# Moving the fill of the second key segment to ScalarE and re-ordering the queue writes of the key and query parts

### What does this kernel compute?

```python
h = _layernorm(x) * (1 + ca) + sa
Q, K, V = heads(h @ Wq.T + bq), heads(h @ Wk.T + bk), heads(h @ Wv.T + bv)
scores = einsum('bhqd,bhkd->bhqk', Q, K) * scale
c2p = take_along_axis(einsum('bhqd,shd->bhqs', Q, pos_key) * scale, clip(rel + 64, 0, 127))
p2c = take_along_axis(einsum('bhkd,shd->bhks', K, pos_query) * scale, clip(-rel + 64, 0, 127))
scores = scores + c2p + swapaxes(p2c, -1, -2)
x = x + ga * ((softmax(scores) @ V) @ Wo.T + bo)
h = _layernorm(x) * (1 + cb) + sb
x = x + gb * (shared_expert(h) + sum over top-2 experts(h))
```

### What was edited?

VectorE's one operation of 128x768 bf16 for each stack becomes two operations of 128x384 on ScalarE, in two successive slots. The scores of a pair then wait for their own piece. The parts are written in three steps behind the `stage` writes of slots 6 (parts 0 and 1) and 7 (part 2), the ends behind those of slots 7 (end 0) and 8 (ends 1 and 2), each as soon as GpSimd has that piece; the first stack of a batch is read one slot later. GpSimd's work is the same, with other semaphores.

```diff
-            def parts_to_dram(n):
-                for g in range(QG * n - RING, QG * n):
-                    sp.wait_ge(stacked[g % RING], stack_count(g))
-                sp.wait_ge(qk_parts, n + 1)
-                for i in range(3):
-                    write_q_parts(sp, i)
-                    write_k_parts(sp, i)
-
-            def ends_to_dram(n):
-                sp.wait_ge(e_parts, n + 1)
-                for i in range(3):
-                    write_q_ends(sp, i)
-                    write_k_ends(sp, i)
+            def parts_to_dram(n, i):
+                if i == 0:
+                    for g in range(QG * n - RING, QG * n):
+                        sp.wait_ge(stacked[g % RING], stack_count(g))
+                if i < 2:
+                    sp.wait_ge(qk_piece, 2 * (n - 1) + i + 1)
+                else:
+                    sp.wait_ge(qk_parts, n + 1)
+                write_q_parts(sp, i)
+                write_k_parts(sp, i)
+
+            def ends_to_dram(n, i):
+                if i < 2:
+                    sp.wait_ge(e_piece, 2 * (n - 1) + i + 1)
+                else:
+                    sp.wait_ge(e_parts, n + 1)
+                write_q_ends(sp, i)
+                write_k_ends(sp, i)
...
-                if hp == 8 and 0 < n < B:
-                    ends_to_dram(n)
                 for kr, side in raws_at(u):
                     for a in range(2):
                         write_skewed(2 * kr + a, side)
+                if hp == 6 and 0 < n < B:
+                    parts_to_dram(n, 0)
+                    parts_to_dram(n, 1)
                 if hp == 7 and 0 < n < B:
-                    parts_to_dram(n)
+                    parts_to_dram(n, 2)
+                    ends_to_dram(n, 0)
+                if hp == 8 and 0 < n < B:
+                    ends_to_dram(n, 1)
+                    ends_to_dram(n, 2)
...
-                if u == 4:
+                if u == 2:
                     later_loads()
-                if (u + 9) % QG == 0 and 2 <= (u + 9) // QG < NG:
-                    stack((u + 9) // QG)
+                for g in range(2, NG):
+                    if u == QG * g - (8 if g % QG == 0 else 9):
+                        stack(g)
...
-                pe.wait_ge(k_whole, heads[0] // QG + 1)
+                pe.wait_ge(k_whole, k + 1)
...
+            def fill_keys(g, a):
+                k = 2 * (g % RING) + a
+                act.wait_ge(stacked[g % RING], stack_count(g))
+                act.activation(k_rows[:, k, T:2 * KW], k_rows[:, k, 0:2 * KW - T], ACT.Identity,
+                               scale=fixed_sb[:, 6:7], bias=fixed_sb[:, 7:8]).then_inc(k_whole, 1)
...
+                    if half == 1 and u % QG < 2 and 0 <= u // QG + 1 < NG:
+                        fill_keys(u // QG + 1, u % QG)
...
-            def fill_keys(g):
-                g0 = 2 * (g % RING)
-                dve.wait_ge(stacked[g % RING], stack_count(g))
-                dve.tensor_scalar(k_rows[:, g0:g0 + 2, T:2 * KW], k_rows[:, g0:g0 + 2, 0:2 * KW - T],
-                                  fixed_sb[:, 6:7], fixed_sb[:, 7:8], ALU.mult, ALU.add).then_inc(k_whole, 1)
...
-                        if u % QG == 0 and 0 <= u // QG + 1 < NG:
-                            fill_keys(u // QG + 1)
```

More of the change, by code:

```diff
@@ L303, in adaln_layer @@
         e_cut, qk_parts, e_parts, parts_out, k_whole = sem("e_cut"), sem("qk_parts"), sem("e_parts"), sem("parts_out"), sem("k_whole")
+        qk_piece, e_piece = sem("qk_piece"), sem("e_piece")
         stacked = [sem(f"stacked{i}") for i in range(RING)]
@@ L1145, in step_mask, with split_part @@
                                    D_sb[:, n % 2, side, :, h].unsqueeze(2).to_broadcast([P, NB, P]), ALU.mult).then_inc(t_made, 1)
-            def split_part(i, parts, src, left, ones, done):
+            def split_part(n, i, parts, src, left, ones, piece, done):
                 value = src if i == 0 else left
@@ L1151, in split_part @@
                 else:
-                    link(pool.tensor_tensor(parts[i], value, ones, ALU.mult))
+                    pool.tensor_tensor(parts[i], value, ones, ALU.mult).then_inc(piece, 1)
+                    pool.wait_ge(piece, 2 * (n - 1) + i + 1)
                     link(pool.tensor_tensor(left, value, parts[i], ALU.subtract))
@@ L1158, in split_qk @@
                     pool.wait_ge(parts_out, 16 * N_PARTS * n)
-                split_part(i, [q[:, :, :] for q in part], qk[:, :, :], rest[:, :, :], one_b, qk_parts)
+                split_part(n, i, [q[:, :, :] for q in part], qk[:, :, :], rest[:, :, :], one_b, qk_piece, qk_parts)
             def split_ends(n):
@@ L1163, in split_ends @@
                 for i in range(3):
-                    split_part(i, [q[:, :] for q in e_part], e_f[:, :], e_f[:, :], one_sb[:, :].to_broadcast([P, T]), e_parts)
+                    split_part(n, i, [q[:, :] for q in e_part], e_f[:, :], e_f[:, :], one_sb[:, :].to_broadcast([P, T]), e_piece, e_parts)
             def residual(p):
```

### What does the profiler show before the change?

How to read it: one execution, slowest core, us unless ns; L and a number is a source line. 1 busy time by engine, 2 the same in 40 slices (tenths; PEclk the granted TensorE clock), 3 DMA queues, 4 the chain that set the end, 5 groups by cost and what they waited for, 6 DMA issues and landing times.

```text
span 1207.5 us, 25660 instructions
## 1 busy us (share of the span) xinstructions
PE 1033.2 (86%) x8503; PEld 748.8 (62%) x8503; DVE 761.5 (63%) x2142; ACT 736.1 (61%) x1321; POOL 601.8 (50%) x564
## 2 busy tenths in 40 slices
PE   5268799798978898887979788979999888999995
PEld 3146466565656566565656565756666456999995
DVE  6476577577758775875786587758676364333332
ACT  3058587676777686767857676777788421333332
POOL 3365258538655763674476538554541320444441
PEclk9999899898989898988989899989999999999998
DMA  7998999798888889887988799889994433666656
GB/s 196 269 291 266 281 299 313 242 338 269 256 260 294 259 275 303 274 266 250 343 269 260 245 328 285 256 270 287 314 320 137 148 97 96 201 202 203 207 189 222
DMA packets 318661, 304.33 MB, mean 252 GB/s; under 512 B 20499, under 2 KB 290388, under 8 KB 318388
## 3 DMA queue, kind: packets, MB, share of 16 engines
q1 hardware_dynamic: 302754, 286.75, 75.4%
q0 software_dynamic: 4544, 9.38, 2.2%
q10 hardware_dynamic: 11234, 6.56, 2.0%
HBM read 200.43 MB, written 104.20 MB: 252 GB/s over the span
## 4 chain that ended last, share of the span: by engine, by line
PE 57%; DVE 14%; DMA 13%; SPq 7%; issue 6%; ACT 2%; POOL 0%; DVEq 0%; POOLq 0%; ACTq 0%
PE ps L583 36%; PE ps L709 11%; PE ps L586 6%; DMA skewed<-stage 5%; DVE score L1344 4%; DMA winc<-skewed 3%; DVE stage L1327 3%; SPq L362 2%; DMA qk_rows<-e_part 2%; SPq L367 2%; PE ps L729 1%; DMA pT<-expert_rows 1%; PE ps L890 1%; DMA qk<-h_cols 1%; ACT score L1008 1%
## 5 line engine op out<-in xcount | busy, mean ns | idle before, releaser
L1144 POOL TENSOR_TENSOR mask_t<-mask_sb,D_sb 128x512 f32<-128x512 f32 x256 | 264.1, 1054 | 371.9 <-DVE stage L1327 351.7
L1008 ACT ACTIVATE score<-score,low 128x512 f32<-128x512 f32 x512 | 342.6, 723 | 113.6 <-DVE low L1344 112.2
L1344 DVE CUSTOM_DVE_ANT_0 score<-ps,winc 128x512 f32<-128x512 f32 x512 | 330.9, 684 | 111.9 <-PE ps L586 98.6
L1002 ACT ACTIVATE pT<-ps 128x512 f32<-128x512 f32 x512 | 279.2, 596 | 149.1 <-PE ps L709 147.2
L709 PE MATMUL ps<-id_sb,score 128*128 128x128 f32 x2048 | 282.0, 283 | 13.3 <-ACT pT L1002 13.3
L709 PEld LDWEIGHTS ps<-id_sb,score 128*128 128x128 f32 x2048 | 245.4, 149 | 16.8 <-issue 14.5
L1327 DVE TENSOR_TENSOR stage<-ps,mask_t 128x512 f32<-128x512 f32 x256 | 165.9, 683 | 87.4 <-DMA skewed<-stage 63.7
L583 PE MATMUL ps<-k_rows,q_rows 64*128 64x192 bf16 (+3 forms) x1024 | 106.3, 286 | 92.4 <-DVE stage L1327 46.0
L586 PE MATMUL ps<-id_sb,winp 128*128 128x128 f32 x792 | 170.9, 302 | 0.0
L583 PE MATMUL ps<-pT 128*128 128x128 f32 (+1 forms) x940 | 160.9, 328 | 8.0 <-DMA pT<-in_wpq 7.2
L583 PEld LDWEIGHTS ps<-pT 128*128 128x128 f32 x940 | 145.0, 191 | 20.2 <-DMA pT<-in_wpq 7.2
(11 more groups left out here) (194 smaller groups left out, 1065.4 us busy)
## 6 DMA issues: line engine op xcount, KB each, us to landing
skewed<-stage SPq DMA_DIRECT2D x256, 256.0 KB, 5.4
winp<-skewed SPq DMA_DIRECT2D x128, 512.0 KB, 6.0
winc<-skewed SPq DMA_DIRECT2D x128, 512.0 KB, 7.7
pT<-in_w_cat SPq DMA_DIRECT2D x39, 576.0 KB, 3.9
q_rows<-qk_rows SPq DMA_DIRECT2D x32, 256.0 KB, 3.6
k_rows<-qk_rows SPq DMA_DIRECT2D x32, 256.0 KB, 4.0
qk_rows<-part SPq DMA_DIRECT2D x15, 384.0 KB
pT<-expert_rows SPq DMA_DIRECT2D x39, 130.0 KB, 2.2
```

The lines of the kernel that those rows point to most:

```text
L1002: act.activation(pT[:, u % NPT, :, i * P:(i + 1) * P], ps[:, PT_BANK + o % 2, :].rearrange("p (n q) -> p n q", n=NB), ACT.Copy).then_inc(p ...
L1008: act.activation(score[:, o % NS, :], score[:, o % NS, :], ACT.Exp, scale=-1.0, bias=low[:, o % NS:o % NS + 1]).then_inc(exps, 1)
L1144: pool.tensor_tensor(mask_t[:, raw_count(u, side) % 4, :, :], mask_sb[:, :].unsqueeze(1).to_broadcast([P, NB, P]), D_sb[:, n % 2, side, :, ...
L1344: dve.tensor_tensor_reduce(score[:, o % NS, :], ps[:, ring_bank("s", o), :], winc[:, w0:w0 + T], -1.0, 3.0e38, ALU.add, ALU.min, low[:, o ...
```

### How fast was the old version?

| what | before |
|---|---|
| median of 3 runs (lowest, highest) | 1210.11 us (1209.32, 1216.07) |
| profiled execution: its time, its span | 1209.57 us, 1207.5 us |
| mean granted TensorE clock | 0.956 of full speed |
| busy: TensorE, VectorE, ScalarE, GpSimd | 1033.2, 761.5, 736.1, 601.8 us |
| hardware DMA queue that SyncE feeds, share of 16 engines | 75.4% |
| TensorE busy in 325 to 435 us, a stretch of about one batch | 96.11 of 110 us, clock 0.92 |
| TensorE busy in 334 to 348 us, round the end writes | 7.79 of 14 us, clock 0.75 |
| TensorE busy in 396 to 406 us, round a fill | 5.70 of 10 us, clock 0.82 |
| VectorE's 32 fills (L1333): min, median, max | 0.470, 0.687, 4.082 us |
| idle time of TensorE's weight loads put down to these fills | 22.3 us in 5 waits |
| ScalarE busy in 325 to 435 us | 78.89 of 110 us |
| ScalarE's copies (L1002) waiting for TensorE | 147.2 us in 161 waits |

### What was predicted before the run?

TensorE was taken to bound the attention, busy 96 of 110 us in a batch. Ends 30, fill 20, exponentials -6 and clock 10, less 8 us for moved queueing, leave 46 us and 1164 us, between 1143 and 1188.

### Did it help?

Change in run time: -1.7%.

| what | before | after |
|---|---|---|
| median (lowest to highest), 4 runs each | 1213.09 us (1209.32 to 1216.76) | 1192.95 us (1190.42 to 1193.48) |
| ratio after to before, 95% interval | | 0.983 (0.9805 to 0.9856) |
| profiled execution: its time, its span | 1209.57, 1207.5 us | 1193.06, 1190.8 us |
| busy: TensorE, VectorE, ScalarE, GpSimd | 1033.2, 761.5, 736.1, 601.8 us | 1033.6, 728.9, 772.6, 599.1 us |
| TensorE's wait for `stage`, 105 to 875 us | 39.2 us | 3.0 us |

The account below looks back on a forecast made before the run.

Parts of the forecast that it names:

- issuing the ends behind the stage writes saves 30 of 39 us: SyncE queue: end writes issued ahead of the stage writes make TensorE wait 39.2 us; issuing them behind saves 30.
- the ends have the slack of two slots, the bytes that move cost 8 us of later loads, and the late first stack costs nothing in the sum: SyncE queue: ends spread over three slots have two slots' slack; 8 us taken off for queueing that moves elsewhere.
- the sentence on how the time could end slower: Writes behind slots 6 to 8 delay window loads and first stack, ScalarE's fills delay exponentials: about 1220 us; slower, chance 0.03.
- the fill on ScalarE saves 20 us, less 6 for later exponentials: TensorE's wait for the minimum: two ScalarE pieces, about 0.5 us each, save 20 us, less 6 us for later exponentials.
- the clock gives back 10 us over a dozen stalls, of both kinds: TensorE's granted clock stays low after stage and fill stalls: about 1 us for each of a dozen, 10 us.

### Why was the prediction wrong?

**The main cause.** The change gained 20 us because one part of it, the fill, gained 33 us and the other, the re-ordering, lost 10 to 16. The gain is the fill's: with nothing but the fill moved to ScalarE the kernel took 1176.9 us, against 1210.3 us before. The loss is the re-ordering's: it took 1220.0 us alone, and 16 us on top of the fill (1193.0 against 1176.9). It loses because the first stack of each batch now stands behind the stage writes of a SyncE queue that still works off the parts and ends. TensorE waited for it 34.8 us in seven stalls, where before the change it had not waited for it at all. With that one stack issued from ScalarE's queue, and all else as in the change, this wait was 3.7 us and the time 1163.1 us (waits for ScalarE's copies rose by 15 us). It was the only kernel with the re-ordering that was clearly faster than the fill alone.

**Forecast: issuing the ends behind the stage writes saves 30 of 39 us.** The mechanism was right: TensorE's wait for `stage` fell from 39.2 to 3.0 us in the changed kernel, and to 1.6 us with the re-ordering alone. The gain from it was nevertheless nil, for the reason of the next point. (The forecast has the ends spread over three slots. Parts and ends together are; the ends alone stand behind the writes of two.)

**Forecast: the ends have the slack of two slots, the bytes that move cost 8 us of later loads, and the late first stack costs nothing in the sum.** This is the step that failed: the late stack cost 34.8 us of waits. The late first stack stood only in the sentence on how the time could end slower, and not in the sum. The sum asked what waits behind the end writes before the change, not what would wait behind them after it. The trace had what was needed: in the kernel before SyncE issues from 320.5 to 345 us with one pause of 1 us, so a transfer that is moved behind further ones goes out after that backlog. What the slack really was can be counted from the same VectorE operation in both traces (the 13th of its 32 `rsum` operations, of which one ends each group of four heads; it starts at 445.14 us before and at 436.81 us after). Before, the last end write was out at 5.0 us, the stack went out at 12.0, landed at about 16 and was first used at 23.9. After, these were 5.7, 18.3 and 23.0 us, and TensorE, no longer held up at `stage`, was ready for it at 18.0. The stack came 7 us later and TensorE 6 us earlier, against 8 us of slack. The stack's wait, 34.8 us, is nine tenths of the 39.2 us that it was traded for. Placed just ahead of the stage writes it still cost 25.6 us of waits (1176.7 us), a slot earlier 31.4 us of waits for the window loads (1185.6 us); from a second queue 3.7 us, with 15 us more for ScalarE's copies.

**Forecast: the fill on ScalarE saves 20 us, less 6 for later exponentials.** Right in kind, too small. TensorE's wait for the score minimum fell by 26.6 us with the fill alone, and the time by 33.3 us. The 6 us for ScalarE did not show as a net loss, although a piece took 0.70 us and not the 0.5 us of the forecast: TensorE waited 11.5 us for ScalarE's copies with the fill alone, against 9.7 before, and 1.5 us for the fills themselves. The Trainium skill, ScalarE: Activation LUTs, section What ACT_TABLE_LOAD costs, gives 280 ns and 0.833 ns for each element of a row when the bias is a column, and about 93 ns more for each further column operand; here the scale is a column too, so an estimate by that page is 0.69 us for 384 elements. The trace agrees: 0.70 us in the median of 64.

**Forecast: the clock gives back 10 us over a dozen stalls, of both kinds.** For the whole change it gave less: from the 4th to the 28th `rsum` TensorE's busy time for the same 5300 matmuls fell from 585.7 to 581.4 us, by 4.3. For the long fills alone the forecast was too low: with only the fill moved the same stretch became 33.8 us shorter, 20.5 us of it idle time and 13.2 us busy time (15.6 and 9.4 us in the four whole batches in the middle). Around one long fill (513.8 to 523.8 us before) the granted clock was 0.66 and TensorE busy 6.5 of 10 us; in the like stretch with the fill on ScalarE (504.6 to 514.6 us) 1.00 and 9.5. That is one stretch and not the balance: in this batch TensorE's busy time did not fall (98.6 and 98.8 us), and the clock was 0.83 in another stretch of it (484.6 to 494.6 us). It fell by 2.7 to 4.0 us in four other batches. With the whole change there is no such gain round the ends: the low clock of 0.66 merely moved from the stage stall (453.8 to 463.8 us) to the stack stall (455.4 to 465.4 us).

**Why the fill was long.** Before the change five of 32 fills took 3.96 to 4.08 us, the others 0.47 to 0.91. All five fell on the slot in which GpSimd runs two mask products and then the first part of the next batch without a gap. Each began 0.04 to 0.19 us after the first of these products had begun and ended 0.22 to 0.23 us after the third operation had ended. Cutting the fill in two on VectorE left a piece of 3.26 to 3.98 us in each of these slots and the time at 1210.3 us, against 1212.4 us before in the same session. The Trainium skill, SBUF — State Buffer, section SBUF: two separate sides, says that VectorE in a two-port mode and GpSimd take a shared pair of ports as an exclusive lock for a whole instruction, and that ScalarE's accesses never wait for another engine. The trace agrees so far as the VectorE fill was long only beside GpSimd, and no ScalarE piece took over 0.75 us. By that rule alone, though, the fill should have got in after the product that it met, within about 1 us; it let two more operations pass, and what decides which engine is next is not shown. Nor does a run here show that VectorE was in such a mode, or vary GpSimd's work: that GpSimd holds up the fill is argued from the times, while that the fill is short on ScalarE is measured.

**What stays open.** The re-ordering alone was 10 us slower than before though TensorE's waits came to 97 us in both. The profiled executions put half of it on the clock: between the 4th and the 28th `rsum`, 5.9 us are slower matmuls, 5.2 of them in the seventh batch (granted clock 0.91 instead of 0.95), and 4.7 us are idle time. Why the clock was lower there was not isolated.

### What carries over to other kernels?

When a burst of transfers is moved behind others in a busy queue, write down what stands behind it in its new place and when that is needed; here the trade was 39 us of one wait for 35 us of another. A read that depends on the burst itself may do better from a second queue, as here: the queue that had just issued the burst came to it late, or had to stand still for the landing. The engine of the second queue then stands still in its place (15 us more of waits for ScalarE), so choose one with room. And a median of 0.7 us says nothing of an operation whose longest is 4 us: look at what ran beside the long ones, and at whether another engine has that neighbour.

### What did the runs show of the hardware that was not expected?

- An operation of VectorE on 128x384 bf16 took 0.37 us at the least and up to 3.98 us beside GpSimd's back-to-back products; with twice the size it had taken up to 4.08 us. Passes from one GpSimd operation to the next did not always let it in: in the long cases two went by.
- Taking five stalls of about 4.4 us away gained 33 us, and the granted clock rose: over four batches from 0.93 to 0.96, with 9.4 us less busy time of TensorE for the same matmuls.
- Issuing the two reads of the first stack took SyncE 0.36 and 0.46 us before the change, and 1.54 and 1.06 us in its later place (transfers behind the end writes took 0.6 to 2.0 us each), so the queue's lag grew in the very place where the stack stood. ScalarE's queue issued the same reads in 0.46 and 0.50 us while SyncE took about 1.8 us for each of four `stage` writes. From there the k_rows read took 7.4 us to land, against 4.7 us from SyncE's queue in the changed kernel.
